# A four-layer graph network on one core: the second layer's output bias spread by two turns of its column, and the third normalization's scaling on GpSimd

## The chip, the cores and the metric

The kernel runs on one core of one Trainium2 chip. The metric is the device time of the program in microseconds (us). Three executions took 744.77, 747.46 and 751.14 us; their median, 747.46 us, is the time before the change. The engines are TensorE (PE in the profile; PEld is its weight load), VectorE (DVE), ScalarE (ACT), GpSimd (POOL) and SyncE (SP), which issues most DMAs.

## What is computed

There are 64 graphs of 128 nodes with 128 features each, and a 128x128 adjacency matrix for each graph. Each of four layers adds a graph network of the normalized input to its input. The first two layers walk over the graphs or over the nodes in sequence; the change touches the other two:

```python
h = jnp.maximum(_layernorm(x, axis=-1), 0.0)
# third layer
aggregated = jnp.einsum('bnm,bmd->bnd', adj, h)
g = (1.0 + eps) * h + aggregated
x = x + (jax.nn.relu(g @ W1 + b1) @ W2 + b2)
# fourth layer
h = jnp.maximum(_layernorm(x, axis=-1), 0.0)
n = layer_norm(h, ln_gamma, ln_beta)
agg = jnp.einsum('bij,bjh->bih', adj, n)
conv = jnp.einsum('bkh,ho->bko', agg, W_rel) + b_rel + jnp.einsum('bkh,ho->bko', n, W_root)
x = x + h + jax.nn.relu(conv)
```

The code above is cut, with the inner layers' names made plain. All data is float32. The third and fourth layer need three normalizations per graph: of x ahead of the third layer (number 0 in the code), of x ahead of the fourth (number 1), and of that one's result (number 2, the third normalization of the title).

## The kernel before, in words

The program has three stages in time. The first (to about 213 us) computes layer one graph by graph; the second (to about 596 us) computes layer two node by node; the third (from about 596 us to the end at 744.7 us) computes layers three and four for all graphs in one software pipeline. Only the third stage is changed.

In the third stage each engine runs its own list of steps in the order that `graph_by_graph` sets: for s = 0, 1, 2, ... it goes through a list of pairs (lag, step) and calls step(s - lag). A step that is wrapped in `second` works only when its graph number is odd, and then for two graphs, a pair. Engines meet only through semaphores, and each engine works through its own list strictly in order, so a wait holds up all that stands behind it. Buffers have 6 slots (SLOTS), that is three pairs.

TensorE's list for a pair of graphs: two products with the adjacency and eps (`aggregate`, 128 columns each), the product with W1 in two halves of 256 columns (`mlp_in`, L1449 and L1450), the bias b2 (`bias2`), four products with W2 (`mlp_out`, 128 columns), two turns of the normalized h (`turn_n3`, L1471), two products with the relation and root weights (`rel_root`, 256 columns) and two with the adjacency (`conv`, 128 columns). Most go through the helper `add` and so carry its line, L1185. In the trace an ordinary float32 product is two records, a turn is one.

`bias2` opens the bank into which `mlp_out` accumulates. It writes b2 to all 128 rows for both graphs, as a product of the identity with `b2_bc`, a tile that holds b2 in each of its 128 rows and that the loading DMA has spread.

A normalization takes four or five steps. VectorE takes the statistics (`spread3`, L1101) and aggregates them to mean and variance in `mv3` (`aggregate3`, L1108). GpSimd computes the inverse deviation into `rs3` for a pair (`r3`): an addition (L657) and a power (L660) on 128x2 elements; the power waits for the addition's semaphore. For numbers 0 and 1 VectorE then forms minus mean times deviation (`nm3`, L1116) and ScalarE scales and clips (L805, L825). For number 2 VectorE scales itself (`norm_h3`, L1134): h minus the mean, times the inverse deviation, each a column with one value per partition, written to `n3_s`; it increments q_n3, for which TensorE's `turn_n3` waits. Number 2's result is turned by TensorE and scaled by gamma and beta on ScalarE (`turn_g`, L831).

GpSimd's list before is r3 for number 0 at lag 3, for number 2 at lag 15 and for number 1 at lag 12. Most of the tiles of this stage are slots inside one large tile `bdiag` (the third normalization's input `h3_s` and its output `n3_s` too), and the profile calls them all `bdiag`. VectorE's other steps on whole pairs are `x2` (L1090) and `x3h` (L1128), additions of two SBUF tiles, `x3` (L1123) and `finish_a` (L1139), which read one operand from PSUM, and `finish_b` (L1147), with two SBUF tiles. In the first layer GpSimd has two operations on 128x128 elements, a product of two tiles (L612) and a multiply-add with two constants (L606). It has a single scaling by a column, on the 64x128 tile `diag` (L638), in the second stage.

Of the kernel before, what the change touches and what calls it, by code (L numbers as in the profile page):

```python
# [18 lines left out]
ALU = mybir.AluOpType  # L19
# [3 lines left out]
P = 128  # L23
# [6 lines left out]
SLOTS = 6  # L30
# [6 lines left out]
def need(eng, sem, count):  # L37

    if isinstance(count, int) and count <= 0:
        return  # L40
    eng.wait_ge(sem, count)
# [13 lines left out]
def graph_by_graph(total, steps):  # L55

    for s in range(total + max(lag for lag, _ in steps)):
        for lag, step in steps:
            if 0 <= s - lag < total:
                step(s - lag)  # L60


def second(step):

    return lambda t: step(t, t // 2) if t % 2 == 1 else None
# [21 lines left out]
def graph_layers(nc, d, out):  # L87
    x, adj = d["x"], d["adj"]
    T, N, D = x.shape
# [10 lines left out]
    with ExitStack() as ctx:  # L100
        def sb(name, shape):
            return ctx.enter_context(nc.sbuf_tensor(name, shape, F32))

        def sem(name):
            return ctx.enter_context(nc.semaphore(name))

        banks = [ctx.enter_context(nc.psum_tensor(f"bank{i}", [P, 512], F32)) for i in range(8)]


        ident = sb("ident", [P, P])  # L110
# [8 lines left out]
        w2 = sb("w2", [P, 2, P])  # L119
        wrr = sb("wrr", [P, 2, P])  # L120
        p_bc = sb("p_bc", [P, P])
        b2_bc = sb("b2_bc", [P, P])
        brel_bc = sb("brel_bc", [P, P])
        b_nat = sb("b_nat", [16, P])
        bcol = sb("bcol", [P, 16])
# [201 lines left out]
        def slots(width=1, space=bdiag[:, :]):  # L327
            first = taken[0]
            taken[0] += SLOTS * width
            return space[:, first * P:taken[0] * P].rearrange("p (u n) -> p u n", u=SLOTS)  # L330

        st3 = sb("st3", [P, 3, SLOTS, 6])
        mv3 = sb("mv3", [P, 3, SLOTS, 2])
        rs3 = sb("rs3", [P, 3, SLOTS, 3])
        h2_s, agg_s, hid_s, h3_s, n3_s = slots(), slots(), slots(2), slots(), slots()
# [6 lines left out]
        def two(tile, p):  # L342

            return tile[:, 2 * (p % HALF):2 * (p % HALF) + 2, :]
# [18 lines left out]
        q_rs = [sem(f"q_rs{i}") for i in range(3)]  # L363
        q_nm = [sem(f"q_nm{i}") for i in range(2)]
        q_h2 = sem("h2_ready")
        q_agp, q_ags = sem("agg_product"), sem("agg_copied")
        q_hip, q_his = sem("hidden_product"), sem("hidden_ready")
        q_w2p, q_x3 = sem("w2_product"), sem("x3_ready")
        q_h3, q_x3h, q_n3 = sem("h3_ready"), sem("x3h_ready"), sem("n3_ready")
        q_n3p, q_g3 = sem("n3_turned"), sem("g3_ready")  # L370
# [11 lines left out]
        def _(sp):  # L382
# [5 lines left out]
            def load_x4(t, q, u, w):  # L388

                if t == 1:  # L390
                    sp.dma_start(x_res[:, 2:UN, :], x[2:UN, :, :].rearrange("t n d -> n t d")).then_inc(s_xload[0], 16)
                    load_four(1)
                if t % UN == 3 and t // UN + 2 < T // UN:
                    load_four(t // UN + 2)
                if t == LATE:
                    load_late()
# [21 lines left out]
            def load_late():  # L418

                for dst, src in ((w1[:, :, :], d["L2_gnn_W1"].rearrange("p (c k) -> p c k", c=2)),  # L420
                                 (w2[:, :, :], d["L2_gnn_W2"].rearrange("(c p) k -> p c k", p=P)),
                                 (wrr[:, 0, :], d["L3_gnn_W_rel"]), (wrr[:, 1, :], d["L3_gnn_W_root"]),
                                 (b2_bc[:, :], d["L2_gnn_b2"].partition_broadcast(P)),
                                 (brel_bc[:, :], d["L3_gnn_b_rel"].partition_broadcast(P)),
                                 (eps1[:, :], d["L2_gnn_eps"].partition_broadcast(P))):
                    sp.dma_start(dst, src).then_inc(s_wload3, 16)
# [82 lines left out]
            for m in range(NBLK):  # L509
                if 0 < m < NBLK - 1:  # L510
                    load_near(m)
                for k in range(BLK):
                    n = m * BLK + k
# [44 lines left out]
        def _(pool):  # L558
            g = nc.gpsimd
# [91 lines left out]
            def r3(i, read):  # L651

                def step(t, p):
                    mv, rs = two(mv3[:, i, :, :], p), two(rs3[:, i, :, :], p)
                    need(pool, read, t - SLOTS + 1)
                    pool.wait_ge(q_mv[i], t + 1)
                    g.tensor_tensor(rs[:, :, 0:1], mv[:, :, 1:2], epsc[:, 0:2].rearrange("p (a b) -> p a b", b=1),  # L657
                                    ALU.add).then_inc(q_ve[i], 1)
                    pool.wait_ge(q_ve[i], p + 1)
                    g.tensor_tensor(rs[:, :, 1:2], rs[:, :, 0:1], mhalf[:, 0:2].rearrange("p (a b) -> p a b", b=1),  # L660
                                    ALU.pow).then_inc(q_rs[i], 1)
                return second(step)

            graph_by_graph(T, [(3, r3(0, q_h2)), (15, r3(2, q_n3)), (12, r3(1, q_h3))])


        @block.scalar
# [176 lines left out]
        def _(dve):  # L844
            v = nc.vector
# [252 lines left out]
            def spread3(i, tile, ready, together):  # L1098
                def step(t):
                    dve.wait_ge(ready, t // together + 1)  # L1100
                    v.bn_stats(st3[:, i, t % SLOTS, :], tile(t)).then_inc(q_st[i], 1)  # L1101
                return step

            def aggregate3(i):
                def step(t):
                    u = t % SLOTS
                    dve.wait_ge(q_st[i], t + 1)
                    v.bn_aggr(mv3[:, i, u, :], st3[:, i, u, :]).then_inc(q_mv[i], 1)  # L1108
                return step

            def nm3(i, read):
                def step(t, p):
                    mv, rs = two(mv3[:, i, :, :], p), two(rs3[:, i, :, :], p)
                    need(dve, read, t - SLOTS + 1)
                    dve.wait_ge(q_rs[i], p + 1)
                    v.scalar_tensor_tensor(out=rs[:, :, 2:3], in0=mv[:, :, 0:1], scalar=-1.0, in1=rs[:, :, 1:2],  # L1116
                                           op0=ALU.mult, op1=ALU.mult).then_inc(q_nm[i], 1)
                return second(step)
# [8 lines left out]
                dve.wait_ge(q_h3, t + 1)  # L1127
                v.tensor_tensor(x_two(p), x_two(p), two(h3_s, p), ALU.add).then_inc(q_x3h, 1)  # L1128

            def norm_h3(t):  # L1130
                u = t % SLOTS
                need(dve, q_n3p, t - SLOTS + 1)
                dve.wait_ge(q_rs[2], t // 2 + 1)
                v.tensor_scalar(n3_s[:, u, :], h3_s[:, u, :], mv3[:, 2, u, 0:1], rs3[:, 2, u, 1:2], ALU.subtract,  # L1134
                                ALU.mult).then_inc(q_n3, 1)

            def finish_a(t, p):
                dve.wait_ge(q_cvp, t + 1)
                v.tensor_tensor(two(cb_s, p), banks[4 + p % 2][:, :].rearrange("p (j c n) -> p j c n", j=2, c=2)[:, :, 1, :],  # L1139
                                brel_bc[:, :].rearrange("p (a n) -> p a n", a=1).to_broadcast([P, 2, P]),  # L1140
                                ALU.add).then_inc(q_cb, 1)

            def finish_b(t, p):
# [4 lines left out]
                                       op0=ALU.max, op1=ALU.add).then_inc(q_o, 1)  # L1148

            graph_by_graph(T, [(0, second(x2)), (10, second(x3)), (24, second(finish_b)), (13, nm3(1, q_h3)), (1, spread3(0, x_of, q_x2, 2)),  # L1150
                               (15, aggregate3(2)), (23, second(finish_a)), (11, spread3(1, x_of, q_x3, 2)), (17, norm_h3),
                               (3, nm3(0, q_h2)), (1, aggregate3(0)), (11, aggregate3(1)), (17, second(x3h)),
                               (14, spread3(2, h3_of, q_h3, 1))])

# [2 lines left out]
        def _(pe):  # L1157
            mm, turn = nc.tensor.matmul, nc.tensor.transpose
# [25 lines left out]
            def add(out_, l, r, start=False):  # L1184
                return mm(out_, l, r, start=start, stop=True, skip_group_check=True)  # L1185
# [266 lines left out]
            def bias2(t, p):  # L1452
                if p == 0:
                    pe.wait_ge(q_x2, HALF)
                need(pe, q_x3, p - 1)
                add((banks[2], banks[6])[p % 2][:, 0:2 * P], ident[:, :],
                    b2_bc[:, :].rearrange("p (a n) -> p a n", a=1).to_broadcast([P, 2, P]), True)

            def mlp_out(t):
                p, j = t // 2, t % 2  # L1460
# [19 lines left out]
            def conv(t):  # L1480
# [3 lines left out]
                add(banks[4 + p % 2][:, (2 * j + 1) * P:2 * (j + 1) * P], ac_in[:, u, :], y1_s[:, u, :]).then_inc(q_cvp, 1)  # L1484

            graph_by_graph(T, [(9, second(bias2)), (10, mlp_out), (21, rel_root), (7, second(mlp_in)), (6, aggregate), (18, turn_n3),
                               (22, conv)])

# [24 lines left out]
```

## Time and profile before

| what | value |
|---|---|
| median of three executions | 747.46 us |
| the profiled execution | 746.46 us, span 744.7 us |
| PE busy over the span | 692.0 us, 93% |
| DVE busy | 653.7 us, 88% |
| ACT busy | 466.5 us, 63% |
| POOL busy | 248.1 us, 33% |
| mean granted TensorE clock | 0.967 of full speed |
| third stage | from about 596 us to 744.7 us |

The span runs from the first to the last instruction of the profiled execution; 1.8 us of its time lie outside. The shares are means over three stages with different limits, so a change in the third stage has to be read from that stage alone. Matmul records overlap in the trace, and the distance from one start to the next is what one costs TensorE.

### The profile page before, as it was taken

To read this page: it belongs to the slowest core of one execution; us is meant where nothing else is said; L and a number is where in the kernel's file an instruction comes from. 1 tells how busy PE (TensorE), PEld (TensorE's weight loads), DVE (VectorE), ACT (ScalarE), POOL (GpSimd) and SP (SyncE) were. 2 spreads that over 40 slices of the span, in tenths; PEclk is the share of its full clock that TensorE was granted. 3 is DMA by queue.
4 is the path that set the end of the run, shared out by engine and by line. 5 is a ranking of instruction groups with operands and counts; after the bars stand their busy time and mean duration, and the time that the engine had idled before them with its cause. 6 is when DMAs were issued, how large, how long until landed. Compare 5 with 4: busy or idle time off the path is not lost. (4 is left out here: it accounts for less than half of the span.)

```text
span 744.7 us, 19558 instructions
## 1 busy us (share of the span) xinstructions
PE 692.0 (93%) x4800; PEld 618.2 (83%) x4800; DVE 653.7 (88%) x3043; ACT 466.5 (63%) x1464; POOL 248.1 (33%) x564
## 2 busy tenths in 40 slices
PE   5999999999998988898889999899888999999996
PEld 3999999999987977777777787777777889999994
DVE  6999999999958788888888888888888669999986
ACT  4899999999964344433444334444434368888874
POOL 5566566665527200020001100000000048767752
PEclk9999999999998699999999999999998589999999
DMA  5444444433235754323344333442221132444423
GB/s 156 115 104 120 129 115 104 119 105 104 74 72 143 96 84 123 114 73 107 89 121 120 73 102 99 122 115 78 84 67 64 58 98 72 123 130 126 136 78 93
DMA packets 120278, 76.40 MB, mean 103 GB/s; under 512 B 29128, under 2 KB 111564, under 8 KB 119796
## 3 DMA queue, kind: packets, MB, share of 16 engines
q1 hardware_dynamic: 117640, 73.26, 35.9%
q0 software_dynamic: 1440, 1.38, 1.6%
q8 instruction: 41, 0.67, 0.4%
q14 instruction: 69, 0.57, 0.3%
q10 hardware_dynamic: 1088, 0.52, 0.2%
HBM read 53.78 MB, written 21.33 MB: 101 GB/s over the span
## 5 line engine op out<-in xcount | busy, mean ns | idle before, releaser
L1185 PE MATMUL bank<-xh,w_t 128*128 128x128 f32 (+1 forms) x642 | 138.6, 304 | 4.8 <-ACT xh L763 0.3
L774 ACT ACTIVATE rg<-bank,bias 128x64 f32<-128x64 f32 x128 | 40.2, 314 | 154.8 <-PE bank L1185 154.8
L1185 PEld LDWEIGHTS bank<-xh,w_t 128*128 128x128 f32 x642 | 101.8, 202 | 21.7 <-DVE xh L1054 20.3
L657 POOL TENSOR_TENSOR rs<-mv,epsc 128x2 f32<-128x2 f32 x96 | 22.2, 231 | 208.2 <-DVE mv L1108 207.8
L1185 PE MATMUL bank<-terms,w_t 128*128 128x64 f32 x254 | 56.8, 307 | 25.9 <-DVE terms L1047 24.9
L1185 PEld LDWEIGHTS bank<-terms,w_t 128*128 128x128 f32 x254 | 40.5, 200 | 46.6 <-DVE terms L1047 45.8
L624 POOL DMA_DIRECT2D bdiag<-an_scr x36 | 21.9, 616 | 170.6 <-DVE xh L1080 158.7
L660 POOL TENSOR_TENSOR rs<-rs,mhalf 128x2 f32<-128x2 f32 x96 | 71.7, 746 | 7.5
L1068 DVE TENSOR_TENSOR wide<-first,xh 128x384 f32<-128x384 f32 (+3 forms) x126 | 65.3, 518 | 4.5 <-DVE xh L1054 0.3
L795 ACT ACTIVATE hc<-bank,bias 128x64 f32<-128x64 f32 x128 | 40.1, 313 | 46.3 <-PE bank L1185 44.0
L1009 DVE TENSOR_TENSOR xh<-xh,wide 128x384 f32<-128x384 f32 (+3 forms) x126 | 64.6, 513 | 0.0
L1185 PE MATMUL bank<-early,w_t 128*128 128x128 f32 x384 | 64.1, 277 | 0.0
L1185 PEld LDWEIGHTS bank<-early,w_t 128*128 128x128 f32 x384 | 58.5, 193 | 3.4
L1273 PE MATMUL bank<-below,ident 128*128 128x128 f32 x322 | 61.1, 303 | 0.0
L1185 PE MATMUL bank<-bdiag,slots 128*128 128x128 f32 (+1 forms) x288 | 58.2, 304 | 1.2 <-DMA bdiag<-an_scr 0.8
L1185 PE MATMUL bank<-rx,w_t 128*128 128x64 f32 x256 | 54.0, 294 | 3.5 <-DVE rx L1031 2.8
L612 POOL TENSOR_TENSOR zw_s<-z_s,w_s 128x128 f32<-128x128 f32 x64 | 29.2, 457 | 78.3 <-ACT z_s L710 76.6
L1185 PEld LDWEIGHTS bank<-rx,w_t 128*128 128x128 f32 x256 | 41.0, 201 | 14.5 <-DVE rx L1031 11.7
L777 ACT ACTIVATE zg<-bank,bias 128x64 f32<-128x64 f32 x128 | 40.1, 313 | 19.7 <-PE bank L1185 18.5
L1185 PE MATMUL bank<-fresh,w_t 128*128 128x64 f32 x254 | 52.1, 289 | 0.0
L1054 DVE TENSOR_TENSOR xh<-terms,fresh 128x128 f32<-128x128 f32 x127 | 37.1, 292 | 16.8
L1042 DVE TENSOR_TENSOR terms<-first,terms 128x128 f32<-128x128 f32 x127 | 37.0, 292 | 16.1 <-DMA first<-c_scr 1.4
(152 smaller groups left out, 2186.7 us busy)
## 6 DMA issues: line engine op xcount, KB each, us to landing
first<-c_scr SPq DMA_DIRECT2D x15, 320.0 KB, 3.5
first<-c_scr SPq DMA_DIRECT2D x15, 288.0 KB, 4.1
first<-in_adj_dram SPq DMA_DIRECT2D x64, 64.0 KB, 1.8
at_scr<-slots SPq DMA_DIRECT2D x64, 64.0 KB, 1.9
ae_scr<-slots SPq DMA_DIRECT2D x64, 64.0 KB, 1.9
an_scr<-first SPq DMA_DIRECT2D x64, 64.0 KB, 2.1
bdiag<-ae_scr SPq DMA_DIRECT2D x32, 128.0 KB, 2.2
bdiag<-at_scr SPq DMA_DIRECT2D x32, 128.0 KB, 2.3
```

The costliest lines, as they stand in the source:

```text
L612: g.tensor_tensor(zw_s[:, :], z_s[:, :], w_s[:, u % 2, :], ALU.mult).then_inc(zo_done, 1)
L657: g.tensor_tensor(rs[:, :, 0:1], mv[:, :, 1:2], epsc[:, 0:2].rearrange("p (a b) -> p a b", b=1), ALU.add).then_inc(q_ve[i], 1)
L660: g.tensor_tensor(rs[:, :, 1:2], rs[:, :, 0:1], mhalf[:, 0:2].rearrange("p (a b) -> p a b", b=1), ALU.pow).then_inc(q_rs[i], 1)
L774: a.activation(rg[:, :], bR[:, col:col + T], ACT.Sigmoid, bias=bias[:, 2:3]).then_inc(s_r2, 1)
L777: a.activation(zg[:, :], bZ[:, col:col + T], ACT.Sigmoid, bias=bias[:, 3:4]).then_inc(s_z2, 1)
L795: a.activation(hc[:, :], bN[:, k * T:(k + 1) * T], ACT.Tanh, bias=bias[:, 4:5]).then_inc(s_hc, 1)
L1009: v.tensor_tensor(xpb[:, to:n1, :], xpb[:, to:n1, :], rows_, ALU.add).then_inc(done, 1)
L1042: v.tensor_tensor(terms[:, 2:4, :], first[:, cf_first[k] * T:(cf_first[k] + 1) * T].rearrange("p (a b) -> p a b", a=1).to_broadcast([P, 2, ...
L1054: v.tensor_tensor(state_and_next(n), terms[:, 1:5:3, :], fresh[:, :, :], ALU.add).then_inc(s_h, 1)
L1068: v.tensor_tensor(to[:, 0:more, :], first[:, o:o + more * T].rearrange("p (i b) -> p i b", b=T), h_t[:, n:n + 1, :].to_broadcast([P, more, ...
L1185: return mm(out_, l, r, start=start, stop=True, skip_group_check=True)
L1273: mm(bank_tr[:, 0:P], ident[:, :], below[:, :], start=True, stop=True)
```

## The change

Two edits. First, b2 is loaded as a column (`b2_col`, one value per partition) instead of as a tile, and `bias2` turns it twice, once per graph of the pair: a transposing product with the column repeated 128 times as the stationary side and the identity as the moving side, which leaves b2 in each row. Second, the function `norm_h3` moves from VectorE's list to GpSimd's, with the same lag 17, the same operands and the same two waits.

```diff
-        b2_bc = sb("b2_bc", [P, P])
+        b2_col = sb("b2_col", [P, 1])
@@ load_late, on SyncE
-                                 (b2_bc[:, :], d["L2_gnn_b2"].partition_broadcast(P)),
+                                 (b2_col[:, :], d["L2_gnn_b2"].rearrange("(p a) -> p a", a=1)),
@@ GpSimd
-            graph_by_graph(T, [(3, r3(0, q_h2)), (15, r3(2, q_n3)), (12, r3(1, q_h3))])
+            def norm_h3(t):
+                u = t % SLOTS
+                need(pool, q_n3p, t - SLOTS + 1)
+                pool.wait_ge(q_rs[2], t // 2 + 1)
+                g.tensor_scalar(n3_s[:, u, :], h3_s[:, u, :], mv3[:, 2, u, 0:1], rs3[:, 2, u, 1:2], ALU.subtract,
+                                ALU.mult).then_inc(q_n3, 1)
+
+            graph_by_graph(T, [(3, r3(0, q_h2)), (17, norm_h3), (15, r3(2, q_n3)), (12, r3(1, q_h3))])
@@ VectorE
-            def norm_h3(t):
...
-                               (15, aggregate3(2)), (23, second(finish_a)), (11, spread3(1, x_of, q_x3, 2)), (17, norm_h3),
+                               (15, aggregate3(2)), (23, second(finish_a)), (11, spread3(1, x_of, q_x3, 2)),
@@ TensorE, bias2
-                add((banks[2], banks[6])[p % 2][:, 0:2 * P], ident[:, :],
-                    b2_bc[:, :].rearrange("p (a n) -> p a n", a=1).to_broadcast([P, 2, P]), True)
+                for j in range(2):
+                    mm((banks[2], banks[6])[p % 2][:, j * P:(j + 1) * P], b2_col[:, :].to_broadcast([P, P]), ident[:, :],
+                       start=j == 0, stop=True, is_transpose=True, skip_group_check=True)
```

GpSimd's queue in the middle of the third stage, for one pair, as it was (names in brackets are the semaphores waited for; q_mv0 to q_mv2 say that mean and variance of normalization 0, 1 or 2 are there, q_ve and q_rs that the addition and the power are done):

```order
L657 TENSOR_TENSOR rs<-mv,epsc 128x2 [waits q_mv0,h2_ready]
L660 TENSOR_TENSOR rs<-rs,mhalf 128x2 [waits q_ve0]
L657 TENSOR_TENSOR rs<-mv,epsc 128x2 [waits q_mv2,n3_ready]
L660 TENSOR_TENSOR rs<-rs,mhalf 128x2 [waits q_ve2]
L657 TENSOR_TENSOR rs<-mv,epsc 128x2 [waits q_mv1,h3_ready]
L660 TENSOR_TENSOR rs<-rs,mhalf 128x2 [waits q_ve1]
```

The same place after the change:

```order
L657 TENSOR_TENSOR rs3<-mv3,epsc 128x2 [waits q_mv0,h2_ready]
L660 TENSOR_TENSOR rs3<-rs3,mhalf 128x2 [waits q_ve0]
L668 TENSOR_SCALAR bdiag<-bdiag,mv3,rs3 128x128 [waits q_rs2,n3_turned]
L657 TENSOR_TENSOR rs3<-mv3,epsc 128x2 [waits q_mv2,n3_ready]
L660 TENSOR_TENSOR rs3<-rs3,mhalf 128x2 [waits q_ve2]
L668 TENSOR_SCALAR bdiag<-bdiag,mv3,rs3 128x128 [waits q_rs2,n3_turned]
L657 TENSOR_TENSOR rs3<-mv3,epsc 128x2 [waits q_mv1,h3_ready]
L660 TENSOR_TENSOR rs3<-rs3,mhalf 128x2 [waits q_ve1]
```

Two scalings per pair now stand in this queue, one ahead of number 2's addition and one behind number 2's power; nothing else on it has moved.

TensorE's queue where a pair's bias is written, before:

```order
L1185 MATMUL bank<-bdiag 128x128
L1185 MATMUL bank<-b_bc,ident 128x256
L1185 MATMUL bank<-w,bdiag 128x128 x2
L1185 MATMUL bank<-wrr,bdiag 128x256
L1449 MATMUL bank<-bdiag,w 128x256
```

and after:

```order
L1185 MATMUL bank<-bdiag 128x128
L1457 MATMUL bank<-ident,b_col 128x128 x2
L1185 MATMUL bank<-w,bdiag 128x128 x2
L1185 MATMUL bank<-wrr,bdiag 128x256
L1449 MATMUL bank<-bdiag,w 128x256
```

One product of 256 columns has become two turns of 128 columns in its place.

## Rows read from the trace of the kernel before

**Rows 1.** The page: its span.

```profile
span 744.7 us, 19558 instructions
```

**Rows 2.** Busy time by stretch of the third stage.

```profile
core 0: us, PE busy (x) PEld busy (x) DVE busy (x) ACT busy (x) POOL busy (x), PEclk, DMA share, GB/s
...
650.00:660.00 10.00, 10.00 (x68) 9.33 (x67) 9.62 (x54) 8.57 (x23) 6.80 (x14) 1.00 0.42 120
...
720.00:730.00 10.00, 9.25 (x58) 7.51 (x56) 8.97 (x44) 6.72 (x16) 4.06 (x10) 1.00 0.27 72
```

**Rows 3.** Who waited for whom, 612 to 722 us.

```profile
engine line waited for: us in total, times, longest us
POOL rs L657 <- DVE mv L1108: 23.3, 24, 2.3
...
DVE x_res L1123 <- PE bank L1185: 5.1, 17, 0.8
```

**Rows 4.** Groups by shape, 612 to 722 us: count, busy us, mean ns, idle before.

```profile
L660 POOL TENSOR_TENSOR rs<-rs,mhalf 128x2 f32<-128x2 f32 x80 | 60.3, 754 | 6.3
...
L657 POOL TENSOR_TENSOR rs<-mv,epsc 128x2 f32<-128x2 f32 x79 | 18.7, 237 | 23.7 <-DVE mv L1108 23.3
...
L1185 PE MATMUL bank<-b_bc,ident 128*128 128x256 f32 x55 | 16.5, 380 | 0.0
```

**Rows 5.** Timeline of TensorE, one pair: start us, us, what.

```profile
656.42 0.27 PE L1471 MATMUL bank<-ident,bdiag 128*128 128x128 f32 x1
656.53 0.39 PE L1185 MATMUL bank<-bdiag 128*128 128x128 f32 x2
...
658.19 0.60 PE L1185 MATMUL bank<-b_bc,ident 128*128 128x256 f32 x2
658.62 0.61 PE L1185 MATMUL bank<-w,bdiag 128*128 128x128 f32 x4
...
660.59 0.27 PE L1471 MATMUL bank<-ident,bdiag 128*128 128x128 f32 x1
```

**Rows 6.** Timeline of GpSimd in the same pair; in brackets idle time ahead.

```profile
656.88 0.94 POOL L660 TENSOR_TENSOR rs<-rs,mhalf 128x2 f32<-128x2 f32 x1
...
659.79 0.20 POOL L657 TENSOR_TENSOR rs<-mv,epsc 128x2 f32<-128x2 f32 x1 [0.98 <-DVE mv L1108]
660.06 0.69 POOL L660 TENSOR_TENSOR rs<-rs,mhalf 128x2 f32<-128x2 f32 x1
660.77 0.22 POOL L657 TENSOR_TENSOR rs<-mv,epsc 128x2 f32<-128x2 f32 x1
```

**Rows 7.** Timeline of VectorE beside it.

```profile
656.87 0.41 DVE L1090 TENSOR_TENSOR x_res<-x_res,bdiag 128x256 f32<-128x256 f32 x1
...
658.64 0.33 DVE L1134 TENSOR_SCALAR bdiag<-bdiag,mv,rs 128x128 f32<-128x128 f32 x1
...
660.55 0.39 DVE L1128 TENSOR_TENSOR x_res<-x_res,bdiag 128x256 f32<-128x256 f32 x1
```

**Rows 8.** GpSimd over the whole run: its operation with two constants.

```profile
L606 POOL TENSOR_SCALAR omz_s<-z_s 128x128 f32<-128x128 f32 x64 | 19.1, 298 | 0.0
```

**Rows 9.** Timeline around the one scaling by a column on GpSimd.

```profile
253.72 1.01 POOL L638 TENSOR_SCALAR diag<-diag,eps 64x128 f32<-64x128 f32 x1 [11.71 <-DMA diag<-in_adj_dram]
253.78 0.42 DVE L1068 TENSOR_TENSOR wide<-first,xh 128x256 f32<-128x256 f32 x1
...
254.73 0.23 DVE L1031 TENSOR_TENSOR rx<-rg,xh 128x64 f32<-128x64 f32 x1 [0.52 <-ACT rg L774]
```

**Rows 10.** Timeline of GpSimd in the first layer.

```profile
101.76 0.30 POOL L606 TENSOR_SCALAR omz_s<-z_s 128x128 f32<-128x128 f32 x1
102.01 0.29 POOL L600 TENSOR_SCALAR_AFFINE_SELECT slots<-first 128x128 f32<-128x128 f32 x1
```

**Rows 11.** L1134 on VectorE: shortest, median, longest ns; first and last start.

```profile
L1134 DVE TENSOR_SCALAR bdiag<-bdiag,mv,rs x64: 315/331/346, 615.0 to 735.8; 128x128 f32<-128x128 f32 x64
```

**Rows 12.** Timeline of VectorE: the 51st scaling.

```profile
716.70 0.33 DVE L1134 TENSOR_SCALAR bdiag<-bdiag,mv,rs 128x128 f32<-128x128 f32 x1
```

More of the change, by code:

```diff
@@ L1128, in x3h @@
                 v.tensor_tensor(x_two(p), x_two(p), two(h3_s, p), ALU.add).then_inc(q_x3h, 1)
-            def norm_h3(t):
[L1131 to L1135, printed above, removed]
             def finish_a(t, p):
```

## The prediction

> **What bounds the kernel now.** The change is confined to the third stage, so the first view is the busy time by stretch [rows 2]. From 650 to 660 us TensorE is busy for 10.00 of 10 us at full granted clock (1.00, the 2.4 GHz level), and the stretches from 610 to 720 us that are left out there read the same; VectorE has 9.62, ScalarE 8.57, GpSimd 6.80. From 720 us TensorE drops to 9.25: the pipeline drains and latency takes over. The waits of 612 to 722 us [rows 3] agree: VectorE waits for TensorE, GpSimd waits for VectorE, and no wait of TensorE's is worth more than parts of a microsecond. So for some 110 us the program goes at TensorE's pace. The timeline gives it: the turn L1471 of one pair starts at 656.42, that of the next at 660.59 [rows 5], so a pair takes 4.16 to 4.17 us. The reader should see two things: only what shortens TensorE's list helps, and everything else has just what is left of 4.16 us.
>
> **What is left on GpSimd.** In 612 to 722 us it made 80 powers [rows 4], three per pair, so 26.7 pairs. It waited 23.3 us for VectorE's mean and variance [rows 3], 0.87 us per pair. The other 4.16 - 0.87 = 3.29 us are taken: three times an addition (mean 237 ns), the wait for its semaphore and a power (mean 754 ns) [rows 4]. GpSimd's 6.80 of 10 understates this, since the gap between addition and power is not busy time.
>
> **Edit 1, the bias.** It removes a product that reaches from 658.19 to 658.62 in starts, 0.43 us, and adds two turns. A turn from the same list, L1471, moves the next product on by 656.53 - 656.42 = 0.11 us [rows 5], so two take 0.22. The new ones have a repeated column as stationary side, which I take at the price of L1471's tile; they could cost from that up to the full 0.43 if the repeated column loaded slowly. The saving is 0.21 us per pair, TensorE's pace 4.16 - 0.21 = 3.95. The 55 half-products of 612 to 722 us [rows 4] are 27.5 pairs: 27.5 x 0.21 = 5.8 us if TensorE stays the bound. The four or five pairs ahead of 612 us lie where TensorE has pauses; I take nothing for them. The loading DMA, now one column, runs in the first layer and costs nothing here: its semaphore is first waited for in the second stage.
>
> **Edit 2, off VectorE.** VectorE loses two scalings of 0.33 us per pair [rows 11]. It waits 5.1 / 26.7 = 0.19 us per pair for TensorE [rows 3], so it holds at most 3.97 us now, level with the new pace of 3.95; without the scalings, some 0.25 us each net of overlap, it has 3.5 and cannot bind. Alone this is worth nothing, as TensorE sets the pace.
>
> **Edit 2, onto GpSimd.** Per pair two scalings join its queue. Behind each stand the additions and powers on which all three normalizations hang. The duration of one decides everything, and the trace does not show this operation at this size. Lower bound: the same opcode with two constants on 128x128, 298 ns [rows 8]. Upper bound: the one scaling whose operand is a column, L638 on 64x128, 1.006 us [rows 9]. L638 has only one column, the new operation two.
>
> L638 includes a wait, and another place shows how to take it out. The power at 656.88 took 0.94 us where that at 660.06 took 0.69 [rows 6]; at 656.87 VectorE had begun an addition of two SBUF tiles that ended at 657.28 [rows 7]. The excess, 0.25 us, reaches to 0.15 us before that end. L638 started at 253.72; VectorE's L1068, also with two SBUF tiles, ran from 253.78 to 254.20 [rows 9]. By the same reading it was held until 254.05, for 0.33 us, and 0.67 us are its own; VectorE starts nothing more until 254.73. I take 0.67 us, nearest in kind (a column operand), and leave the second column's price to the range. Successive operations overlap a little: L606 took 0.30 us and the next started 0.25 us after it [rows 10]. So each occupies 0.62 us, two 1.24.
>
> GpSimd then needs 3.29 + 1.24 = 4.53 us per pair: more than TensorE's new 3.95 and more than the old 4.16. GpSimd becomes the bound, and edit 1 is lost behind it. It matches 3.95 at a scaling of 0.38 us and 4.16 at 0.48.
>
> The added waits are harmless: the one for the power is on GpSimd's own earlier work, the one for TensorE's turn concerns a slot used three pairs earlier. Nor does latency decide: VectorE's scaling started at 658.64 and ended at 658.97 for a turn at 660.59 [rows 5, 7], and the one on GpSimd stands right behind its power.
>
> **The sum.** The first scaling starts at 615.0 [rows 11], the 51st at 716.70 [rows 12]: 25 pairs in 101.7 us. At 4.53 us they take 113.2, +11.5. From this goes once the cover that scaling had ahead of its turn, 1.6 us, before TensorE notices. From the 51st scaling to the last at 735.8 [rows 11] are 6.5 pairs in 19.1 us. Normalization 0 has finished there, and after four more pairs number 1, so GpSimd needs 4 x (2.19 + 1.24) + 2.5 x (1.10 + 1.24) = 19.6 us; with the longer scaling also in the drain's chain of statistics, power, scaling and turn I take +1.6. Sum +11.5 us: 746.5 + 11.5 = 758.0 for an execution like the profiled one. That one (span 744.7 us [rows 1]) is 1.0 us under the median of 747.46, and the three shown differ by 6.4, so I keep 758 for the median.
>
> **Rivals.** *Hidden, faster.* If a scaling costs 0.30 us, near the operation with constants, GpSimd needs 3.29 + 0.50 = 3.79, under 3.95. Then edit 1's 5.8 us are earned: 746.5 - 5.8 = 740.7, or 741.6 from the median. For it speaks that L606 has the same opcode and its 64 executions average 298 ns [rows 8]; against it L638. The point is a scaling under 0.38 us. By the Trainium skill, GPSIMD Engine Reference, section 4.1 (engine selection), a one-input elementwise operation on GpSimd runs roughly at line rate, which would put it near VectorE's 0.33 us and give this rival's time; L606 agrees with 298 ns, L638 does not.
>
> *Each column has its price.* If the 0.67 - 0.30 = 0.37 us is the price of one column, two make 1.04 us, occupying 0.99. GpSimd needs 5.27 per pair: 25 x 5.27 - 101.7 = +30.1, and +5.3 in the drain, -1.6: 780. L638 taken whole gives nearly the same.
>
> *VectorE held instead.* A GpSimd operation on 128 columns might hold back VectorE's additions of two SBUF tiles. VectorE would need 3.5 + 1.24 = 4.74 per pair, 25 x 4.74 - 101.7 = +16.8, 763. Against it: the addition at 660.55 began inside the power of 660.06 and took 0.39 us, no more than the one at 656.87 with 0.41 [rows 6, 7]; but a power reads only two elements. The Trainium skill, SBUF — State Buffer, section "SBUF: two separate sides", has it that the shared port pair is an exclusive lock, held for a whole instruction by whichever of the two engines starts first. In the one direction the trace agrees (0.94 against 0.69 us), in the other not for the power.
>
> *Turns no cheaper.* The bias gains nothing: 758 still if GpSimd binds, 746.5 if it doesn't.
>
> **Chances.** GpSimd as the bound with scalings of 0.5 to 0.85 us, 750 to 768: 0.52. Two column prices, about 780: 0.08. VectorE held: 0.05. Hidden, 739 to 743: 0.25. A scaling between 0.38 and 0.5 us, 742 to 750: 0.10. The forecast is the likeliest, 758. The range, 740 to 775, reaches to the hidden case and leaves out the dearest scalings and the best hidden ones. About 1% (7.5 us) is what a measurement of this kernel can tell from no change. Slower by over 1% wants more than 754.9, a scaling above 0.59 us by the same sum: 0.55, the bound's greater part with the two dear rivals. Faster by over 1% wants less than 740.0, so the hidden case must also gain in the ramp or the drain: 0.11. Within 1%: 0.34.
>
> **What would show it.** Right: GpSimd's group for the scaling shows a mean near 0.67 us, its idle ahead of L657 nearly vanishes, TensorE shows waits on the scaling, and pairs start every 4.5 us. The turns of b2 start 0.11 us apart. Wrong: a mean under 0.38 us with TensorE still at 10.00 of 10 and a pair every 3.95 us; or VectorE's additions longer than 0.41 us.

## The result, and the profile after

The changed kernel takes 765.72 us (median of four, 764.93 to 770.59) against 746.17 us for the kernel before (median of four): ratio 1.0265, 95% interval 1.0217 to 1.0314. It is slower, as forecast, and within the range of 740 to 775; the forecast of 758 was 7.7 us short. The profiled execution has a span of 763.2 us, 18.5 more than before [rows 1]. The first line of the profile's page, and from its part 4 the chain of work that ended last, by engine:

```profile
span 763.2 us, 19558 instructions
...
POOL 16%; PE 4%; issue 3%; DVE 1%; ACT 0%; POOLq 0%; DVEq 0%; ACTq 0%
```

The same part of the kernel before:

```profile
PE 22%; ACT 1%; DVE 0%; issue 0%; ACTq 0%; DVEq 0%
```

GpSimd's instructions are now 16% of the span in that chain, where before it held 22% of TensorE's and none of GpSimd's. The same view by stretch as in [rows 2], of the changed kernel:

```profile
core 0: us, PE busy (x) PEld busy (x) DVE busy (x) ACT busy (x) POOL busy (x), PEclk, DMA share, GB/s
...
650.00:660.00 10.00, 9.37 (x62) 8.01 (x60) 7.67 (x40) 7.47 (x21) 9.18 (x17) 1.00 0.37 107
...
740.00:750.00 10.00, 6.06 (x32) 4.04 (x30) 6.87 (x33) 5.10 (x11) 9.15 (x16) 1.00 0.23 65
```

From 650 to 660 us TensorE has lost its full stretch (9.37 for 10.00) at the same full clock, VectorE went from 9.62 to 7.67, and GpSimd from 6.80 to 9.18. From 740 to 750 us GpSimd is the only one above 9. Its 9.18 is as full as it gets here: the rest is the gap between an addition and its power (0.08 us, three times per pair) and one idle 0.18 us ahead of a scaling, as the rows below show.

The waits of 612 to 722 us, to be read against [rows 3], and GpSimd's groups in the same stretch, against [rows 4]:

```profile
engine line waited for: us in total, times, longest us
DVE rs L1123 <- POOL rs L660: 26.1, 26, 1.4
ACT bdiag L832 <- DVE rs L1123: 24.8, 23, 1.6
```

```profile
L660 POOL TENSOR_TENSOR rs<-rs,mhalf 128x2 f32<-128x2 f32 x70 | 51.6, 737 | 5.5
L668 POOL TENSOR_SCALAR bdiag<-bdiag,mv,rs 128x128 f32<-128x128 f32 x47 | 37.6, 800 | 4.0 <-POOL rs L660 3.7
L657 POOL TENSOR_TENSOR rs<-mv,epsc 128x2 f32<-128x2 f32 x70 | 14.0, 200 | 0.6 <-DVE mv L1115 0.6
```

Before, GpSimd waited 23.3 us for VectorE. Now the arrow points the other way: VectorE waits 26.1 us for GpSimd's powers, ScalarE 24.8 us for VectorE, and GpSimd waits for hardly anything but its own power. The scaling takes 0.80 us in the median; the two that take 1.3 come in the drain, the end of the third stage in which the pipeline empties:

```profile
L668 POOL TENSOR_SCALAR bdiag<-bdiag,mv,rs x64: 790/800/1306, 613.3 to 754.6; 128x128 f32<-128x128 f32 x64
```

One pair on GpSimd, from power to power of normalization 2 (before: [rows 6]):

```profile
659.28 0.80 POOL L660 TENSOR_TENSOR rs<-rs,mhalf 128x2 f32<-128x2 f32 x1
660.26 0.80 POOL L668 TENSOR_SCALAR bdiag<-bdiag,mv,rs 128x128 f32<-128x128 f32 x1 [0.18 <-POOL rs L660]
661.02 0.20 POOL L657 TENSOR_TENSOR rs<-mv,epsc 128x2 f32<-128x2 f32 x1
661.30 0.71 POOL L660 TENSOR_TENSOR rs<-rs,mhalf 128x2 f32<-128x2 f32 x1
661.97 0.20 POOL L657 TENSOR_TENSOR rs<-mv,epsc 128x2 f32<-128x2 f32 x1
662.25 0.69 POOL L660 TENSOR_TENSOR rs<-rs,mhalf 128x2 f32<-128x2 f32 x1
662.92 0.80 POOL L668 TENSOR_SCALAR bdiag<-bdiag,mv,rs 128x128 f32<-128x128 f32 x1
663.69 0.20 POOL L657 TENSOR_TENSOR rs<-mv,epsc 128x2 f32<-128x2 f32 x1
663.97 0.80 POOL L660 TENSOR_TENSOR rs<-rs,mhalf 128x2 f32<-128x2 f32 x1
```

The powers at 659.28 and 663.97 are 4.69 us apart. Between their starts lie two scalings, three additions and two more powers, with no wait for another engine. 4.69 us is the pace of this kernel. VectorE's small step L1123 waits in the same rhythm, and TensorE's two turns of b2 (L1457, two records in one row) come once in it:

```profile
662.11 0.16 DVE L1123 SCALAR_TENSOR_TENSOR rs<-mv,rs 128x2 f32<-128x2 f32 x1 [1.07 <-POOL rs L660]
...
666.80 0.16 DVE L1123 SCALAR_TENSOR_TENSOR rs<-mv,rs 128x2 f32<-128x2 f32 x1 [1.08 <-POOL rs L660]
```

```profile
664.29 0.38 PE L1457 MATMUL bank<-ident,b_col 128*128 128x128 f32 x2
664.51 0.61 PE L1185 MATMUL bank<-w,bdiag 128*128 128x128 f32 x4
...
668.98 0.38 PE L1457 MATMUL bank<-ident,b_col 128*128 128x128 f32 x2
```

666.80 - 662.11 and 668.98 - 664.29 are both 4.69 us. The turns of b2 take 664.51 - 664.29 = 0.22 us for the pair, where the product took 0.43 [rows 5].

### The profile page after: what moved, and what is told of

Read it like the earlier page. It is cut to its first block and busy times, and to the rows that moved or that the text cites. A ratio compares the mean times of both kernels' runs of the same rounds, so it can differ in the third digit from the quotient of the medians.

```text
span 763.2 us, 19558 instructions
## 1 busy us (share of the span) xinstructions
PE 691.8 (91%) x4800; PEld 606.9 (80%) x4800; DVE 641.7 (84%) x2979; ACT 469.2 (61%) x1464; POOL 295.1 (39%) x628
## 5 line engine op out<-in xcount | busy, mean ns | idle before, releaser
L1185 PE MATMUL bank<-xh,w_t 128*128 128x128 f32 (+1 forms) x642 | 135.3, 298 | 5.0 <-ACT xh L770 0.3
L1185 PEld LDWEIGHTS bank<-xh,w_t 128*128 128x128 f32 x642 | 98.8, 197 | 22.2 <-DVE xh L1061 20.9
L657 POOL TENSOR_TENSOR rs<-mv,epsc 128x2 f32<-128x2 f32 x96 | 19.4, 202 | 174.4 <-DVE mv L1115 174.4
L1273 PE MATMUL bank<-below,ident 128*128 128x128 f32 x322 | 57.8, 290 | 0.2 <-ACT slots L795 0.2
L668 POOL TENSOR_SCALAR bdiag<-bdiag,mv,rs 128x128 f32<-128x128 f32 x64 | 52.2, 816 | 5.4 <-POOL rs L660 4.9
L1185 PE MATMUL bank<-bdiag 128*128 128x128 f32 x256 | 50.8, 287 | 3.0 <-ACT bdiag L812 1.9
```

The lines of the kernel that those rows point to most:

```text
L668: g.tensor_scalar(n3_s[:, u, :], h3_s[:, u, :], mv3[:, 2, u, 0:1], rs3[:, 2, u, 1:2], ALU.subtract, ALU.mult).then_inc(q_n3, 1)
L1273: mm(bank_tr[:, 0:P], ident[:, :], below[:, :], start=True, stop=True)
```

## The experiments

Each kernel was compared with the kernel before on its own chip, so ratios are given. "Pace" is the time per pair of graphs.

**Edit 1 alone.** The scaling stays on VectorE; the bias is turned:

```diff
-                add((banks[2], banks[6])[p % 2][:, 0:2 * P], ident[:, :],
-                    b2_bc[:, :].rearrange("p (a n) -> p a n", a=1).to_broadcast([P, 2, P]), True)
+                for j in range(2):
+                    mm((banks[2], banks[6])[p % 2][:, j * P:(j + 1) * P], b2_col[:, :].to_broadcast([P, P]), ident[:, :],
+                       start=j == 0, stop=True, is_transpose=True, skip_group_check=True)
```

> Edit 1 alone: b2 is turned from its column, the third normalization's scaling stays on VectorE. Theory (TensorE sets the pace, a turn of the repeated column costs 0.11 us like the turn in the same list): a pair every 3.95 us in place of 4.16, 746.2 - 5.8 = 740.4 us, ratio 0.992. Rival 1 (the repeated column loads slowly, two turns cost what the product did): 746 us, a pair every 4.16. Rival 2 (VectorE, at up to 3.97 us per pair, is the next bound): a pair between 3.95 and 4.05, 741 to 744 us, with TensorE waiting for VectorE.

738.35 against 744.47 us, ratio 0.9922, interval 0.9900 to 0.9944: the first reading holds in its size. TensorE is full again in most stretches:

```profile
650.00:660.00 10.00, 10.00 (x72) 9.47 (x71) 10.00 (x57) 8.70 (x24) 7.01 (x16) 1.00 0.51 146
```

VectorE is at 10.00 of 10 too, so it has nothing left either. From the fifth turn of the third normalization to the 45th, 619.0 to 698.9 us, the mean pace is 4.00, a little over 3.95. Most pairs are 3.95 apart; the greater part of the difference comes at one place, where the turns at 660.00 and 664.68 are 4.68 apart. VectorE had waited there for a DMA, its scaling came late, and TensorE waited for it:

```profile
661.05 0.43 DVE L1090 TENSOR_TENSOR x_res<-x_res,bdiag 128x256 f32<-128x256 f32 x1 [0.85 <-DMA bdiag<-h_scr]
...
663.00 0.30 PE L1472 MATMUL bank<-ident,bdiag 128*128 128x128 f32 x1 [0.32 <-DVE bdiag L1134]
```

So the second rival is there only as 1% of the pace: VectorE keeps up with 3.95, but has no room to make up for a delay. This kernel has the lowest ratio of the study and is faster than the kernels before and after the change.

**Edit 2 alone.** The changed kernel with the product of the identity in `bias2` put back.

> Edit 2 alone: the scaling on GpSimd, b2 spread by the identity product as before. Theory (GpSimd's queue of 4.69 us per pair is the bound whatever TensorE's list costs between 3.95 and 4.16): 765 us like the changed kernel, a pair every 4.69 us. Rival (the turns of b2 take part in the loss, for example by delays around them on TensorE): 755 to 760 us. Rival (TensorE's 0.21 us per pair still add to GpSimd's pace): 770 us.

762.4 us, ratio 1.0246, interval 1.0211 to 1.0282, pace 4.70. Within the intervals that is the ratio of both edits together, 1.0265. With GpSimd as the bound, 0.21 us per pair on TensorE weigh nothing, which is how edit 1's 0.8% was lost.

**Constants for the columns.**

```diff
-                g.tensor_scalar(n3_s[:, u, :], h3_s[:, u, :], mv3[:, 2, u, 0:1], rs3[:, 2, u, 1:2], ALU.subtract,
+                g.tensor_scalar(n3_s[:, u, :], h3_s[:, u, :], 0.5, 1.5, ALU.subtract,
```

> The changed kernel with two constants (0.5 and 1.5) in place of the two columns of the scaling on GpSimd; so the third normalization isn't computed, all waits and tiles are the same. Theory (the columns make the operation dear): it falls from 0.80 to 0.30 us, GpSimd needs 4.69 - 2 x 0.50 = 3.69 us per pair, under TensorE's 3.95, and the time is 740 to 741 us. Rival (the move itself costs, by the order in GpSimd's queue or by VectorE being held back, whatever the operands are): 750 us or more.

754.65 us, ratio 1.0136 (1.0109 to 1.0163), pace 4.51. The theory misses, since the operation did not fall to 0.30 us. The rival's time, 750 us or more, is met, but its reason is not needed: the operation is dear by itself.

```profile
L668 POOL TENSOR_SCALAR bdiag<-bdiag x64: 643/647/814, 611.4 to 743.2; 128x128 f32<-128x128 f32 x64
```

So the two columns account for only 0.15 of the 0.80 us, and the rest is in the operation with constants. The theory "the columns make it dear" falls here. The pace fell by 0.18 us and not by 2 x 0.15, mainly because the power of normalization 2 takes 0.96 us here (at 664.11) and 0.80 in the changed kernel; the next run shows the same.

**One column.**

```diff
-                g.tensor_scalar(n3_s[:, u, :], h3_s[:, u, :], mv3[:, 2, u, 0:1], rs3[:, 2, u, 1:2], ALU.subtract,
+                g.tensor_scalar(n3_s[:, u, :], h3_s[:, u, :], mv3[:, 2, u, 0:1], 1.5, ALU.subtract,
```

> The changed kernel with the mean as a column and a constant 1.5 in place of the deviation (so the third normalization isn't scaled by its deviation). Theory (each column costs the same, (0.80 - 0.30) / 2 = 0.25 us): the operation takes 0.55 us, GpSimd 4.19 us per pair, 746 + 25 x (4.19 - 4.07) + 1 = 750 us. Rival (the price reckoned from the one scaling in the second stage, 0.67 us): 4.43 us per pair, 756 us. Rival (any column costs 0.50 us, the second nothing): 0.80 us and 765 us.

760.57 us, ratio 1.0217 (1.0175 to 1.0260), and the scaling takes 0.72 us:

```profile
L668 POOL TENSOR_SCALAR bdiag<-bdiag,mv x64: 712/722/1052, 610.4 to 748.5; 128x128 f32<-128x128 f32 x64
```

0.65, 0.72, 0.80: each column costs 0.075 us. None of the three expectations had that. There is a second lesson in its timeline: two scalings of 0.08 us less should have made the pace 4.53, yet the power of normalization 2 still comes every 665.58 - 660.89 = 4.69 us.

```profile
660.89 0.97 POOL L660 TENSOR_TENSOR rs<-rs,mhalf 128x2 f32<-128x2 f32 x1
...
665.58 0.96 POOL L660 TENSOR_TENSOR rs<-rs,mhalf 128x2 f32<-128x2 f32 x1
```

That power takes 0.96 to 0.97 us here and 0.80 in the changed kernel: it starts at 660.89, just after one of VectorE's additions of two SBUF tiles (L1097, 0.40 us from 660.88), where in the changed kernel that addition had begun 0.18 us ahead of the power (663.79 and 663.97). What the scalings saved is given back.

**Another pair of operations.** With constants and with columns, multiply and add for subtract and multiply:

```diff
-                g.tensor_scalar(n3_s[:, u, :], h3_s[:, u, :], mv3[:, 2, u, 0:1], rs3[:, 2, u, 1:2], ALU.subtract,
-                                ALU.mult).then_inc(q_n3, 1)
+                g.tensor_scalar(n3_s[:, u, :], h3_s[:, u, :], 0.5, 1.5, ALU.mult,
+                                ALU.add).then_inc(q_n3, 1)
```

> As the kernel with two constants in place of the columns, but multiply and add in place of subtract and multiply, the pair of operations of L606 (so the third normalization isn't computed). Theory (what makes the operation dear is mostly the pair subtract, multiply; with multiply, add and constants it costs 0.30 us as in the first layer): GpSimd needs 4.69 - 2 x 0.50 = 3.69 us per pair, no more than TensorE, and the time is that of edit 1 alone, 738.4 against 744.5 us, ratio 0.992. Rival (it is dear because of its tiles or its surroundings in this stage, whatever the operations): 0.65 us again and ratio 1.014.

```profile
L668 POOL TENSOR_SCALAR bdiag<-bdiag x64: 294/300/460, 614.6 to 730.7; 128x128 f32<-128x128 f32 x64
```

0.30 us, and ratio 0.9935 (0.9914 to 0.9957), the interval overlapping edit 1's; the pace from the fifth to the 45th turn is 3.95. So the move to GpSimd costs nothing that these times resolve, if the operation is cheap enough to leave TensorE the bound.

```diff
-                g.tensor_scalar(n3_s[:, u, :], h3_s[:, u, :], mv3[:, 2, u, 0:1], rs3[:, 2, u, 1:2], ALU.subtract,
-                                ALU.mult).then_inc(q_n3, 1)
+                g.tensor_scalar(n3_s[:, u, :], h3_s[:, u, :], rs3[:, 2, u, 1:2], mv3[:, 2, u, 0:1], ALU.mult,
+                                ALU.add).then_inc(q_n3, 1)
```

> The changed kernel with multiply by the deviation's column and then add of the mean's column, in place of subtract and multiply (so the third normalization's value is not the reference's). Theory (a column costs 0.075 us, the pair of operations the rest): 0.30 + 0.15 = 0.45 us, GpSimd needs 4.69 - 2 x 0.35 = 3.99 us per pair, level with TensorE, ratio 0.992 to 0.998. Rival (with columns there is one slow form for any pair of operations): 0.80 us, ratio 1.0265.

```profile
L668 POOL TENSOR_SCALAR bdiag<-bdiag,rs,mv x64: 442/448/862, 616.1 to 741.2; 128x128 f32<-128x128 f32 x64
```

0.45 us, as the theory had it, but ratio 1.0063 (1.0034 to 1.0091) and not below 1. The pace is 4.29, not 3.99:

```profile
661.35 0.38 POOL L657 TENSOR_TENSOR rs<-mv,epsc 128x2 f32<-128x2 f32 x1
661.82 0.95 POOL L660 TENSOR_TENSOR rs<-rs,mhalf 128x2 f32<-128x2 f32 x1
...
665.65 0.38 POOL L657 TENSOR_TENSOR rs<-mv,epsc 128x2 f32<-128x2 f32 x1
666.11 0.95 POOL L660 TENSOR_TENSOR rs<-rs,mhalf 128x2 f32<-128x2 f32 x1
```

The addition takes 0.38 us where it has 0.20 in the changed kernel, and the power behind it 0.95 us. Two of VectorE's additions of two SBUF tiles, L1135 at 661.29 (0.39 us) and L1097 at 661.80 (0.41 us), lie over their starts. The queue loses 0.18 + 0.15, about 0.3 us per pair, to them: the difference between 4.29 and 3.99.

**Lag 18.** The scaling one step later on GpSimd:

```diff
-            graph_by_graph(T, [(3, r3(0, q_h2)), (17, norm_h3), (15, r3(2, q_n3)), (12, r3(1, q_h3))])
+            graph_by_graph(T, [(3, r3(0, q_h2)), (18, norm_h3), (15, r3(2, q_n3)), (12, r3(1, q_h3))])
```

> The changed kernel with the scaling at lag 18 in place of 17 on GpSimd, so that no scaling stands right behind the power that it needs. Theory (the idle 0.18 us between that power and the scaling, once per pair, is the round of a semaphore on the same engine): 4.69 - 0.18 = 4.51 us per pair, 5 us less than the changed kernel, ratio 1.020. Rival (the wait comes back elsewhere, or TensorE's turn now waits since the scaling comes later): 4.69 us or more, ratio 1.0265 or above.

```profile
its engine sat idle before it (us, times) until:
who waited for it (us, times):
  PE bank L1472: 8.0, 21
```

763.8 us, ratio 1.0235 (1.0197 to 1.0273), against 1.0265: the intervals overlap, so the time settles nothing. The profile does: the idle 0.18 us behind the power is gone (no idle ahead of the scaling at all), the pace is 4.62, and TensorE's turn now waits for the scaling, 21 times for 8.0 us in all. So the idle time belongs to a scaling that needs the power just ahead of it on the same engine. The pace fell by 0.07 and not by 0.18 us: more than half comes back, in longer additions and powers (0.39 us at 665.37, 0.98 at 659.23) and in TensorE's waits. Both readings hold in part.

**Shared.** Odd graphs' scaling on GpSimd, even ones' on VectorE, b2 turned; each engine has its own semaphore for it:

```diff
+            def second_norm(t):
+                if t % 2 == 1:
+                    norm_h3(t)
...
-            graph_by_graph(T, [(3, r3(0, q_h2)), (17, norm_h3), (15, r3(2, q_n3)), (12, r3(1, q_h3))])
+            graph_by_graph(T, [(3, r3(0, q_h2)), (17, second_norm), (15, r3(2, q_n3)), (12, r3(1, q_h3))])
...
+            def norm_even(t):
+                if t % 2 == 1:
+                    return
```

> The scaling shared: odd graphs on GpSimd, even ones on VectorE, b2 turned. Theory (GpSimd is free for one 0.77 us per pair and the wait behind the power goes too: 4.69 - 0.77 - 0.18 = 3.74 us, under TensorE's 3.95; VectorE loses 0.25 us per pair): a pair every 3.95 us with no wait of TensorE for the scaling, ratio 0.990 to 0.992, at least as good as edit 1 alone. Rival (GpSimd's additions and powers come late behind even one scaling): ratio 0.995 to 1.00.

742.23 against 747.36 us, ratio 0.9940 (0.9912 to 0.9967). That overlaps edit 1 alone, so it isn't shown to be better or worse. The ratio itself lies between the theory's (0.990 to 0.992) and the rival's (0.995 to 1.00), and its interval reaches into both. The pace decides for the theory: it is 3.96 (621.7 to 700.8 us for 20 pairs). There is no gain over edit 1, whose 4.00 it betters by 0.8 us in all, under what the times resolve.

**The prices by themselves.** Behind the last output of the kernel before, with VectorE idle, 39 scalings of a 128x128 tile on GpSimd, three of each kind. Four of the thirteen kinds:

```diff
+            pool.wait_ge(q_o, NP)
+            for _ in range(3):
+                g.tensor_scalar(spare.pop(), h3_s[:, 0, :], 1.25, 0.75, ALU.mult, ALU.add)
...
+            for _ in range(3):
+                g.tensor_scalar(spare.pop(), h3_s[:, 0, :], 1.25, 0.75, ALU.subtract, ALU.mult)
...
+            for _ in range(3):
+                g.tensor_scalar(spare.pop(), h3_s[:, 0, :], rs3[:, 0, 0, 0:1], rs3[:, 0, 0, 1:2], ALU.subtract, ALU.mult)
...
+            for _ in range(3):
+                g.tensor_scalar(spare.pop()[0:T, :], h3_s[0:T, 0, :], rs3[0:T, 0, 0, 0:1], 0.75, ALU.add, ALU.add)
```

> The kernel before with 39 more scalings of one 128x128 tile on GpSimd into tiles that nobody reads, behind the last output, when VectorE is idle: 13 kinds, three of each. Theory (multiply then add is a fast pair, every other pair costs 0.35 us more, a column 0.075 us): 0.30 us for multiply, add with constants, 0.65 for the other five pairs with constants, 0.45 for multiply, add with two columns, 0.80 for subtract, multiply with two columns, 0.72 and 0.37 for add, add and multiply, add with one column, and 0.7 for the 64-partition add, add with one column, which is the operation of L638 without a wait. Rival (subtract alone is dear): add, multiply and add, add cost 0.30, and L638's time of its own is mostly something else. Rival (the second operation decides, any multiply in second place is dear): mult, subtract and add, add cost 0.30.

In the order of the program (durations in ns: shortest, median, longest). With constants: mult, add; add, mult; subtract, mult; mult, subtract; mult, mult; add, add. Then mult, add and subtract, mult with two columns; add, add and mult, add with one; add, add with one on 64 partitions; and last a single multiply and a single subtract (one mult, add with two columns went to another tile and is not in its row):

```profile
L668 POOL TENSOR_SCALAR early<-bdiag x3: 300/300/301, 741.2 to 741.9; 128x128 f32<-128x128 f32 x3
L670 POOL TENSOR_SCALAR early<-bdiag x3: 299/299/300, 742.3 to 743.0; 128x128 f32<-128x128 f32 x3
L672 POOL TENSOR_SCALAR early<-bdiag x3: 644/644/665, 743.4 to 744.8; 128x128 f32<-128x128 f32 x3
L674 POOL TENSOR_SCALAR early<-bdiag x3: 644/644/658, 745.5 to 746.9; 128x128 f32<-128x128 f32 x3
L676 POOL TENSOR_SCALAR early<-bdiag x3: 299/299/303, 747.6 to 748.4; 128x128 f32<-128x128 f32 x3
L678 POOL TENSOR_SCALAR early<-bdiag x3: 642/642/659, 748.7 to 750.1; 128x128 f32<-128x128 f32 x3
L680 POOL TENSOR_SCALAR early<-bdiag,rs x2: 446/446/446, 750.9 to 751.3; 128x128 f32<-128x128 f32 x2
L682 POOL TENSOR_SCALAR first<-bdiag,rs x3: 795/797/806, 752.2 to 753.7; 128x128 f32<-128x128 f32 x3
L684 POOL TENSOR_SCALAR first<-bdiag,rs x3: 712/719/723, 754.6 to 756.0; 128x128 f32<-128x128 f32 x3
L686 POOL TENSOR_SCALAR first<-bdiag,rs x3: 375/376/376, 756.7 to 757.4; 128x128 f32<-128x128 f32 x3
L688 POOL TENSOR_SCALAR first<-bdiag,rs x3: 711/711/711, 757.8 to 759.1; 64x128 f32<-64x128 f32 x3
L690 POOL TENSOR_SCALAR first<-bdiag x3: 522/532/552, 759.9 to 761.0; 128x128 f32<-128x128 f32 x3
L692 POOL TENSOR_SCALAR first<-bdiag x3: 522/522/528, 761.4 to 762.4; 128x128 f32<-128x128 f32 x3
```

None of the three readings is right in full. The three pairs of multiplies and adds with a multiply in them cost 0.30 us, with multiply first or second. Both pairs with a subtract cost 0.64, and so does add, add. A single operation costs 0.52 to 0.53, more than two of the fast kind. A column adds 0.075 us throughout (0.30, 0.375, 0.45; 0.64, 0.72, 0.80). These are recorded durations. From its start to the next instruction's in the kernels, a scaling keeps the queue for 0.76 to 0.77, 0.69, 0.61, 0.41 and 0.26 to 0.27 us in the forms of 0.80, 0.72, 0.65, 0.45 and 0.30, so the steps between the forms are the same; in the run above about 0.06 us lie idle between two operations with constants (starts at 741.18 and 741.54). The operation of L638 takes 0.711 us when nothing holds it, and on 128 partitions 0.719, so hardly more.

## Why the prediction was right, and where its sizes were off

**The bound.** Right: TensorE before, GpSimd after. Edit 2 alone gives the loss, edit 1 alone a gain of 0.8%, and making only the scaling's duration short (0.30 us) turns the loss into edit 1's gain.

**Edit 1.** Right to the size: 0.22 for 0.43 us per pair, ratio 0.9922 where 740.7 of 746.5 is 0.9922. The repeated column loads like the tile of L1472: their weight loads take 137 and 143 ns in the median. In the two traces the first turn of the third normalization and the last are 116.2 us apart, where they were 120.8 before: 4.6 us less, of which the delay by the DMA had cost 0.7, where 5.8 were reckoned. The rest of the difference of the two spans lies ahead of the first turn, which starts anywhere from 612 to 618 us in the traces of this study. That VectorE stood level with the new pace was also right.

**The price of a scaling.** Mis-sized, the right way: "I take 0.67 us" and it is 0.80, occupying 0.77 where 0.62 was reckoned, so 0.30 us per pair short. Two things went into it. The reading of L638 was nearly right: 0.67 worked out, 0.711 measured alone, so the hold was 0.30 and not 0.33 us. What was missing is the second column, 0.075 us, which the prediction had left to its range. It is not the 0.37 of the rival, which took the difference to L606 for the price of a column. That L638 was near enough is in part luck: its add, add happens to cost what subtract, multiply costs. Most of that difference is the price of the pair of operations: L638 is add, add and L606 multiply, add, and they belong to two classes. The rival *Each column has its price* fell with it.

**What was taken on GpSimd.** Two terms of "3.29 us are taken" were off, in opposite directions. The wait of 0.18 us behind the power that the scaling itself needs was called harmless; it is small but stands on the bounding queue, once per pair. And the 3.29 was too high for a packed queue: now it is three additions at 0.20 and three powers at 0.74 us, 2.97 from start to start. About half of the 0.32 us is shorter instructions (the additions' mean fell from 237 to 200 ns, the powers' from 754 to 737), held less by VectorE. The rest is not split by the runs; part of it is that instructions in a packed queue overlap by 0.03 to 0.04 us. 2.97 + 2 x 0.77 + 0.18 = 4.69, the measured pace; the prediction had 3.29 + 1.24 = 4.53.

**The stretch of 25 pairs.** From the first scaling at 613.27 to the 51st at 730.47 are 117.2 us, +15.5 where the prediction had +11.5: 25 x 0.16 us of pace. The cover of 1.6 us that was taken off did not come off in that way. The first scaling starts 1.7 us earlier, 613.3 for 615.0, which is the same size by luck: that start lies anywhere from 610.4 to 616.1 us in the traces with the same lag, and no run shows that the change moved it.

**The drain.** From the 51st to the last at 754.6 are 24.1 us for 19.1, +5.0 where the prediction had +1.6. With normalization 0 gone, GpSimd was given 3.43 us per pair; it takes 3.90:

```profile
730.47 0.80 POOL L668 TENSOR_SCALAR bdiag<-bdiag,mv,rs 128x128 f32<-128x128 f32 x1 [0.18 <-POOL rs L660]
...
737.14 0.93 POOL L660 TENSOR_TENSOR rs<-rs,mhalf 128x2 f32<-128x2 f32 x1
...
741.04 0.93 POOL L660 TENSOR_TENSOR rs<-rs,mhalf 128x2 f32<-128x2 f32 x1
```

The missing 0.47 us are 0.30 for the two dearer scalings and 0.18 for the wait behind the power; the power at 0.93 us, held for about 0.25, is made up for by the shorter instructions. So four pairs cost 15.6 us for 13.7. The last two and a half, from 746.04 on, take 8.5 us for the 5.9 reckoned, to which the prediction had added 1.1 for the drain's chain of waits. About 1.0 of it is a power of normalization 1 in the fifth pair, which the prediction took to be over after four, and 1.0 the two scalings of 1.3 us, which coincide with two of VectorE's operations on two SBUF tiles, one behind the other. The scaling at 750.07 stands beside L1135 at 750.03 and L1147 at 750.37 (0.42 us each), that at 753.28 beside L1135 at 753.29 and L1147 at 753.65. The sum of all: 15.5 + 5.0 - 1.7 - 0.3 (the end behind the last scaling, 8.6 for 8.9 us) is the 18.5 us of the spans. The prediction's 11.5 was short by 4.0 in the stretch and 3.4 in the drain, less 0.4 at the two ends.

**Where the wait shows.** "TensorE shows waits on the scaling" was wrong: over 612 to 740 us it waits for it once. What comes late first is the power of normalization 1 behind the scalings, then VectorE's L1123, ScalarE's scaling and through them TensorE's operands. Only in the drain, and with lag 18, does a turn wait for its scaling.

**The rivals.** *Hidden* has its point where it was put: at 0.30 us a scaling is hidden, at 0.45 it isn't (0.38 was reckoned). The Trainium skill's GPSIMD Engine Reference, section 4.1 (engine selection), which has one-input operations on GpSimd at roughly line rate, agrees with 0.30 us for the fast pairs against VectorE's 0.33 [rows 11], and not with 0.80. *VectorE held instead* did not occur: over 612 to 740 us, beside 56 of GpSimd's scalings, VectorE's two additions of SBUF tiles average 408 and 394 ns, against 410 and 392 before. One at 663.28 began inside the scaling of 662.92 and took 0.39 us. The Trainium skill, SBUF — State Buffer, section "SBUF: two separate sides", calls the shared ports a lock that holds whichever comes second. The traces agree in one direction: GpSimd is held, by 0.1 to 0.5 us. In the other they do not, as those averages show, and the measurement decides.

## What to carry to other kernels

Before moving work to an engine that looks idle, add up its queue per round of the pipeline with the gaps between dependent small instructions: GpSimd at 6.8 of 10 waited for 0.87 us of 4.16, and not 1.3; packed tight, the same instructions took 2.97, but a wait of 0.18 was added. Price the operation in its exact form, with its two operations and its kinds of operands, since the same opcode on the same tile ranges from 0.30 to 0.80 us on GpSimd. When one edit of a pair helps and the other makes a new bound, each has to be timed alone: edit 1 alone beats both kernels by 0.8% and more.

## What the hardware showed that was not expected

On GpSimd, 128x128 float32: multiply with add (either order) or with multiply 0.30 us, subtract with multiply (either order) 0.64, add, add 0.64, one multiply or subtract alone 0.52 to 0.53, and 0.075 us for each column operand; 64 partitions cost the same as 128 within 0.01 us. A GpSimd instruction that starts under a VectorE operation of two SBUF tiles is held by up to 0.3 us, and by 0.5 where a second such operation follows at once (the scalings of 1.3 us). Which instruction is held changes with the pace: such holds took back 0.16 us per pair with one column, and about 0.3 with the scaling of 0.45 us.
